# Attention and feed-forward on eight cores: weight transfers of the next head issued one per step

## What was changed

The transfers of the next weights are split into four functions. In place of wqn and wuk at step 1 and wqp and wuv at step 2, one of them is issued at each of the steps 4, 5, 6 and 7, the last two in even heads only. Each waits for the last fill that read its own buffer.

```diff
--- before.py
+++ after.py
@@ -623,12 +623,16 @@
         e.wait_ge(o_out[1], 16 * 32)
 
     def gpsimd(e):
-        def load_head(h):
+        def load_wqn(h):
             e.dma_start(wqn[h % 2], t.wqn[h, :, :]).then_inc(wqn_in[h % 2], 16)
+
+        def load_wuk(h):
             e.dma_start(wuk[h % 2], t.wuk[h, :, :]).then_inc(wuk_in[h % 2], 16)
 
-        def load_pair(p):
+        def load_wqp(p):
             e.dma_start(wqp[p % 2], t.wqp[p, :, :]).then_inc(wqp_in[p % 2], 16)
+
+        def load_wuv(p):
             e.dma_start(wuv[p % 2], t.wuv[p, :, :]).then_inc(wuv_in[p % 2], 16)
 
         def rope_add(g):
@@ -659,8 +663,10 @@
 
         e.memset(neg_one[:, :], -1.0).then_inc(one_set, 1)
         e.wait_ge(one_set, 1)
-        load_head(1)
-        load_pair(1)
+        load_wqn(1)
+        load_wuk(1)
+        load_wqp(1)
+        load_wuv(1)
         for g in first:
             if g[0] == "pe":
                 rope_add(g)
@@ -676,12 +682,18 @@
                 k = (n - 242) // 3
                 e.wait_ge(fill_mm, len(groups))
                 e.dma_start(early_chunk(t, k), t.wgu[k // 2, k % 2, :, :]).then_inc(t.w_in[k], 16)
-            if i == 1 and h + 2 < 16 and n < NS:
-                e.wait_ge(fill_mm, max(fill_no["q", h, 3], fill_no["k", h, 3]) + 1)
-                load_head(h + 2)
-            if i == 2 and h % 2 == 0 and h // 2 + 2 < 8 and n < NS:
-                e.wait_ge(fill_mm, max(fill_no["pe", h // 2, 3], fill_no["v", h // 2, 7]) + 1)
-                load_pair(h // 2 + 2)
+            if p == 0 and h + 2 < 16 and i == 4:
+                e.wait_ge(fill_mm, fill_no["q", h, 3] + 1)
+                load_wqn(h + 2)
+            if p == 0 and h + 2 < 16 and i == 5:
+                e.wait_ge(fill_mm, fill_no["k", h, 3] + 1)
+                load_wuk(h + 2)
+            if p == 0 and h % 2 == 0 and h // 2 + 2 < 8 and i == 6:
+                e.wait_ge(fill_mm, fill_no["pe", h // 2, 3] + 1)
+                load_wqp(h // 2 + 2)
+            if p == 0 and h % 2 == 0 and h // 2 + 2 < 8 and i == 7:
+                e.wait_ge(fill_mm, fill_no["v", h // 2, 7] + 1)
+                load_wuv(h // 2 + 2)
         for i in range(2):
             e.wait_ge(wqn_in[i], 16 * 8)
             e.wait_ge(wuk_in[i], 16 * 8)
```

## The program it belongs to

```python
xn   = layernorm(x)
q_a  = rmsnorm(xn @ w_q_a)              # 1536 wide
ckv, kpe = split(xn @ w_kv_a)           # 512 and 64 wide; ckv goes through rmsnorm, kpe through rope
for h in range(16):
    q  = q_a @ w_q_b[h]                 # 128 + 64 wide, the 64 go through rope
    k  = ckv @ w_k_b[h];  v = ckv @ w_v_b[h]
    p  = softmax(causal(q @ [k, kpe].T) * 192 ** -0.5)
    o[h] = p @ v
h   = silu(xn @ w_gate.T) * (xn @ w_up.T)   # 8192 wide
out = x + o @ w_o + h @ w_down.T
```

## Baseline

| | before |
|---|---|
| time, median of 3 runs | 4100.45 us |
| the profiled execution's own time | 4103.75 us |
| its span, slowest core (core 1) | 4102.0 us |
| spans of the other seven cores | 4082.4 to 4094.1 us |
| TensorE busy | 3926.4 us (96%) |
| VectorE, ScalarE, GpSimd busy | 919.4, 813.5, 609.6 us |
| TensorE busy from 560 to 1190 us, in ATT, nine stretches of 70 us | 44.2 to 64.0 us of each 70 us |
| DMA share from 560 to 1190 us, the same stretches | 0.48 to 0.76 |
| granted clock, mean over the span, cores 0 to 7 | 0.988 to 0.991 |

### One profiled run, no edit

One profiled execution on the slowest core, in us unless ns is written; L12 is line 12 of the kernel. 1 busy time (PEld: TensorE's weight loads), 2 busy tenths in 40 slices (PEclk: granted clock), 3 DMA queues, 4 the chain that ended last, 5 costly groups with the idle time before them and its releaser, 6 DMA issues.

```text
span 4102.0 us, 51582 instructions; the slowest of 8 cores (4082.4 to 4102.0 us)
## 1 busy us (share of the span) xinstructions
PE 3926.4 (96%) x18792; PEld 1815.5 (44%) x18792; DVE 919.4 (22%) x1747; ACT 813.5 (20%) x1581; POOL 609.6 (15%) x1234
## 2 busy tenths in 40 slices
PE   7998889888859999999999999999999999999999
PEld 3444444444424444444444444444444444444444
DVE  3315676766641111011100000011100111000000
ACT  3434666666640000000000000000000000000000
POOL 3332333333220000000000000000000000000000
PEclk9999999999989999999999999999999999999999
DMA  9324565555574444444464676644444444666764
GB/s 221 94 68 84 110 109 106 109 109 104 102 154 72 78 77 74 80 72 80 74 139 85 111 118 114 121 76 77 78 73 82 72 79 75 133 107 113 117 102 84
DMA packets 399334, 403.54 MB, mean 98 GB/s; under 512 B 298864, under 2 KB 317424, under 8 KB 396400
## 3 DMA queue, kind: packets, MB, share of 16 engines
q0 software_dynamic: 69552, 240.74, 36.5%
q1 hardware_dynamic: 329536, 159.51, 16.4%
HBM read 536.03 MB, written 33.55 MB: 139 GB/s over the span
## 4 chain that ended last, share of the span: by engine, by line
PE 70%; DVE 0%; issue 0%; DVEq 0%
PE pb L992 43%; PE pb L1014 27%; DVE xo L1045 0%; DVEq L1044 0%; DVEq L1043 0%
## 5 line engine op out<-in xcount | busy, mean ns | idle before, releaser
L992 PE MATMUL pb<-qaT 128*128 128x512 bf16 x5440 | 1184.0, 380 | 3.1 <-PEq L880 3.1
L992 PEld LDWEIGHTS pb<-qaT 128*128 128x128 bf16 x5440 | 532.9, 98 | 647.1 <-issue 7.2
L1014 PE MATMUL pb<-qaT,h_sb 128*128 128x512 bf16 x2816 | 611.7, 379 | 0.0
L992 PE MATMUL pb<-qaT,w 128*128 128x512 bf16 x2752 | 601.0, 379 | 0.0
L1029 ACT ACTIVATE sil<-pb 128x512 f32<-128x512 f32 x256 | 152.8, 597 | 2160.3 <-PE pb L992 2160.3
L1040 DVE TENSOR_TENSOR h_sb<-sil,pb 128x512 bf16<-128x512 f32 x256 | 176.0, 687 | 1608.6 <-PE pb L992 1608.6
L853 ACT ACTIVATE p<-sc,ebias,smr 128x1024 bf16<-128x1024 f32 (+7 forms) x384 | 367.5, 958 | 285.6 <-DVE ebias L814 172.5
L1014 PEld LDWEIGHTS pb<-qaT,h_sb 128*128 128x128 bf16 x2816 | 275.6, 98 | 332.2
L992 PEld LDWEIGHTS pb<-qaT,w 128*128 128x128 bf16 x2752 | 269.3, 98 | 324.7
L808 DVE TENSOR_REDUCE mx<-sc 128x1 f32<-128x1024 f32 (+7 forms) x384 | 349.6, 910 | 150.3 <-PE sc L754 122.8
L1045 DVE TENSOR_TENSOR xo<-pb,xo 128x512 f32<-128x512 f32 x64 | 44.3, 692 | 1060.9 <-PE pb L1014 1060.9
(11 more groups left out here) (120 smaller groups left out, 2194.9 us busy)
## 6 DMA issues: line engine op xcount, KB each, us to landing
qaT<-wgu POOLq DMA_DIRECT2D x170, 512.0 KB, 6.4
qaT<-wdn POOLq DMA_DIRECT2D x88, 512.0 KB, 7.5
w<-wgu POOLq DMA_DIRECT2D x86, 512.0 KB, 6.4
w<-wdn POOLq DMA_DIRECT2D x40, 512.0 KB, 7.5
x_t<-x SPq DMA_DIRECT2D x16, 1024.0 KB, 11.1
xo<-x SPq DMA_DIRECT2D x64, 256.0 KB, 5.9
out<-xo SPq DMA_DIRECT2D x64, 256.0 KB, 6.9
qaT<-wo POOLq DMA_DIRECT2D x20, 512.0 KB, 6.3
```

The source lines that it names most:

```text
L992: mm = e.matmul(PS[2 * s + kind][:, :], w_sb[w % NW][:, ec * 128:(ec + 1) * 128], act_sb[:, ec * 1024 + half * 512:ec * 1024 + half * 512 ...
L1014: mm = e.matmul(PS[tt][:, :], src[:, k * 1024 + tt * 128:k * 1024 + (tt + 1) * 128], w_sb[w % NW][:, q * 512:(q + 1) * 512], start=(c == 0 ...
```

## Measured

Slower: a run takes 2.1% more time than it did.

The time after is 4185.61 us (median of 4 runs) against 4100.4 us, a ratio of 1.021 with a 95% interval of 1.0186 to 1.0233. The kernel became slower by some 85 us, about 2.1%. In some executions the cores of one die or both show a lower granted clock and take some per cent longer; the ratios and the ranges of times in this document leave these out.

A forecast was written before the change was run, and what follows sets the result against it. The prediction took TensorE, and small waits around it at head starts, to bound the kernel. Terms of 1.3 and 1.4 us, summed as about 2.5 us gained of 4100.45 us, gave 4098 us, range 4090 to 4104 us.

The forecast's parts named there:

- The price of a burst: At head starts: head 10 with four transfers took 54.82 us, head 11 with two 54.76 us; two more cost 0.06 us.
- The two small terms of the sum: Over all heads: 1.3 us for the cost of 42 transfers, 1.4 us for eased waits on transposes.
- The slack: On GpSimd at steps 4 to 7: 1.17 us idle ahead of an inverse, so a single weight issue fits.
- The burst comes too late to hurt step 3: At a head's step 3: the P V piece's wait, 0.97 us in head 12, is not due to the weight transfers.
- The small gain from relief: TensorE and ScalarE waits on transposes, 48.7 and 73.6 us, might ease 0.1 us a head, 1.4 us in all.
- The strongest way to a slower kernel: At steps 3 to 6: transfers meet transposes, delaying exponentials; one 0.97 us wait in each of 14 heads, 4114 us.

## Looking back

### Why the prediction was wrong

**The main cause.** The kernel took 4185.61 us in place of 4100.4 us because the bytes of the weight transfers, moved to steps 4 to 7, slow the transposes of P in steps 3 to 6 (7.3 to 14.9 us in head 6, where the median of the stage was 3.2 us before), and there TensorE itself soon needs them. The first P V piece of the head takes the transposes of steps 0 to 3: TensorE waits for it in each of the heads 1 to 13 of the profiled core, 35.8 us in all, where it waited 0.97 us in all before. The exponentials of steps 7 and 8 need the row buffers of steps 3 and 4 (they wait 4.74 and 7.60 us in head 6), and in four heads TensorE waits 3.1 to 5.8 us for one. Behind such waits TensorE runs some steps at its lower clock (granted clock 0.52 from 719 to 736 us in head 6). With each transfer cut to 32 columns and all issues left at steps 4 to 7, the kernel took 0.9969 of the time before (0.9954 to 0.9984) and these P V waits were gone.

**The price of a burst.** The prediction compared a head with four transfers to one with two in the kernel before, found 54.82 against 54.76 us, and took a transfer to cost almost nothing wherever it stands. This step failed. The two heads differ only in the second pair of transfers, and both at the old place; the price belongs to the place. In the kernel before ScalarE waited as long for row buffers (73.6 us against 74.4 us after), but at steps 4 and 5, while TensorE had 16 P V matmuls and 12 matmuls of fills ready and no P V piece needed the slowed transposes yet. At steps 4 to 7 heads with four transfers last 64.1 us and heads with two 57.6 us. (The two small terms of the sum, 1.3 and 1.4 us, make 2.7 and not 2.5 us, and the transfers moved are 40 and not 42; neither matters here.)

**The slack.** The prediction looked for room on GpSimd, found 1.17 us of idleness before an inverse, and called the move harmless. The room was there: with hardly any bytes and all issues at steps 4 to 7 nothing was lost. But the resource in question was not GpSimd: it was the DMA engines that the transfers share with the transposes, and no number of the prediction looked at them for steps 4 to 7.

**The burst comes too late to hurt step 3.** The prediction said that, at the old place, the P V piece at step 3 doesn't wait because of the transfers. This held in the head it read: the wait of 0.97 us ended 0.79 us after the first issue, so it had begun before it. The prediction didn't see how narrow that was. With wqn alone a step earlier, at step 0, the ratio was 1.0164 (1.0115 to 1.0212), and that piece waited 6.28 us in head 6 in place of 1.48 us. The old place lay between two sets of transposes that matter, those of the old head's last tiles and those of steps 3 and 4.

**The small gain from relief.** The prediction counted about 2.5 us gained. There was some 13 us to gain (the ratio of 0.9969 with hardly any bytes), but not at steps 4 to 7. With the transfers at steps 10 to 13 the kernel took the same 0.9969 (0.9953 to 0.9985).

**The strongest way to a slower kernel** named half of the mechanism, transposes met by transfers and an exponential waiting for its row buffer, with a price that was far too small: one wait of 0.97 us in each of 14 heads, 4114 us. The price of a wait was borrowed from another place. The measured head is longer by 6.0 us (60.6 against 54.6 us), and 14 heads make 84 us. TensorE's waits for exponentials rose by only 13.8 us; the larger part, 38.8 us more waiting for transposes by the P V pieces themselves, the prediction did not name. About a third of the added span, 29.6 of 82.0 us, isn't waiting at all but slower matmuls, which it had left out too.

**What spacing does.** With the four transfers one per step from step 1 on, the time is that of the kernel before (0.9985, 0.9968 to 1.0003). At steps 4 to 7 the spread over the steps adds to the change of place: all in a row at step 4 the ratio was 1.0139 (1.0114 to 1.0163), one per step 1.021. In a row TensorE waited as long for transposes (92.7 against 91.4 us) but less for exponentials (12.8 against 32.8 us), which suggests that the later transfers keep back the row buffer that step 8 needs; no run tested that share alone.

### What to carry to other kernels

A prefetch that nobody waits for still has a price, set by whose transfers it meets and by what the engine on the critical path has in hand at that moment. So look, for the new place, at the latency-bound transfers in flight, at everything that waits for one of them (here a matmul that reads the copy and an exponential that reuses the buffer), and at how long the steps are that must hide them: four buffers hid slowed transposes at 4.5 us a step, and not at 1.8 us. Of the places tried, the long steps 10 to 13 were the one where the kernel was as fast as with hardly any bytes (0.9969 of the time before in both).

### What the runs showed of the hardware

Transfers on the GpSimd queue slow DMA transposes of the SyncE queue. Where one transfer of 128 to 384 KB was issued every 4.5 us, five transposes took 5.8 us in the median, against 3.1 us for the same steps without a transfer. With four transfers within 3.8 us, those of steps 3 to 8 took 9.0 us in the median and up to 14.9 us; with 8 KB transfers at the same steps the median of the stage was 3.0 us. The issues on the SyncE queue take longer too: those of steps 5 and 6 took 3.9 and 6.2 us, where the median of an issue around them was 1.3 us. The delay goes both ways: wqp took 13.5 us to land there and 5.6 us at step 12.

And a few microseconds of idleness cost TensorE more than themselves: four matmuls of 512 columns took 1.91 us behind a wait of 3.77 us, at a granted clock of 0.52 (its lower level, 1.2 GHz), against 1.03 us ahead of the wait.
